# Mamba stream: the update of the stream and the skip term go from VectorE to ScalarE and to accumulating transfers issued by GpSimd

## The edit

The carried product now goes to a tile of its own, `yc`. ScalarE copies the skip term from bank 3 into `yi`, and GpSimd adds `yc` to `yi` with an accumulating transfer before the one that was there. ScalarE scales bank 5 by the root mean square into one of two new tiles `xo`, and GpSimd adds it to X with another accumulating transfer, issued at the end of the round. The routing of the second expert layer waits for the transfers of the tiles that each of its groups reads.

```diff
+        xo = [carve(D), sb("xo", [P, D])]
+        yc = sb("yc", [P, DI])
@@ route_dve, stats(g)
                 if r == 0:
                     dve.wait_ge(S(f"x_in{g}"), 16 * B)
+                else:
+                    dve.wait_ge(S("m_xout"), 16 * GT_ * (g + 1))
@@ mamba_dve
             def carried(k):
+                after(dve, "m_car", 16 * k)
                 dve.wait_ge(S("m_inter"), k + 1)
                 dve.wait_ge(S("m_ee"), k + 1)
-                dve.tensor_tensor(by_head(yi[k % 2][:, :]), by_head(across), heads(ee[:, 0:NH], HP), ALU.mult)\
+                dve.tensor_tensor(by_head(yc[:, :]), by_head(across), heads(ee[:, 0:NH], HP), ALU.mult)\
                     .then_inc(S("m_yi"), 1)
-            def skipped(k):
-                p = k % 2
-                dve.wait_ge(S("m_xdp"), k + 1)
-                dve.wait_ge(S("m_yi"), k + 1)
-                dve.tensor_tensor(yi[p][:, :], yi[p][:, :], banks[3][:, :], ALU.add).then_inc(S("m_yd"), 1)
-            def finish(k):
-                dve.wait_ge(S("m_o"), k + 1)
-                dve.wait_ge(S("m_rr"), k + 1)
-                dve.wait_ge(S("m_xm"), k + 1)
-                dve.scalar_tensor_tensor(out=Xk(k), in0=banks[5][:, 0:D], scalar=mss[:, 2:3], in1=Xk(k),
-                                         op0=ALU.mult, op1=ALU.add).then_inc(S("m_x"), 1)
@@ the loop of mamba_dve
                     carried(i)
                     weighted(i)
-                    skipped(i)
                     faded(i)
...
-                if inside(i - 1):
-                    finish(i - 1)
@@ mamba_pool
                 pool.wait_ge(S("m_ms"), k + 1)
+                after(pool, "m_x", k)
...
+            def add_out(k):
+                pool.wait_ge(S("m_x"), k + 1)
+                pool.wait_ge(S("m_xm"), k + 1)
+                pool.dma_start(Xk(k), xo[k % 2][:, :], accum_op=ALU.add).then_inc(S("m_xout"), 16)
+            def add_carried(k):
+                pool.wait_ge(S("m_yd"), k + 1)
+                pool.wait_ge(S("m_yi"), k + 1)
+                pool.dma_start(yi[k % 2][:, :], yc[:, :], accum_op=ALU.add).then_inc(S("m_car"), 16)
             def add_turned(k):
                 p = k % 2
                 pool.wait_ge(S("m_yw"), 64 * (k + 1))
-                pool.wait_ge(S("m_yd"), k + 1)
+                pool.wait_ge(S("m_car"), 16 * (k + 1))
@@ the loop of mamba_pool
             for i in range(FIRST, LAST):
+                if inside(i):
+                    add_carried(i)
                 if inside(i + 3):
                     add_choice(i + 3, 0)
...
                 if inside(i):
                     add_turned(i)
+                if inside(i - 1):
+                    add_out(i - 1)
@@ mamba_act
+            def finish(k):
+                act.wait_ge(S("m_o"), k + 1)
+                act.wait_ge(S("m_rr"), k + 1)
+                after(act, "m_xout", 16 * (k - 1))
+                act.activation(xo[k % 2][:, :], banks[5][:, 0:D], ACT.Identity, scale=mss[:, 2:3]).then_inc(S("m_x"), 1)
+            def skipped(k):
+                act.wait_ge(S("m_xdp"), k + 1)
+                after(act, "m_G", k - 1)
+                act.activation(yi[k % 2][:, :], banks[3][:, :], ACT.Copy).then_inc(S("m_yd"), 1)
@@ the loop of mamba_act
                     sums(i)
+                    skipped(i)
                     decays(i, 0)
                     decays(i, 1)
...
                     channels_bc(i + 2)
+                if inside(i - 1):
+                    finish(i - 1)
                 if inside(i + 2):
                     channels(i + 2)
```

## The program it belongs to

```python
def mamba_block(x):                                   # x is the layer-normed stream, 4 x 1024 x 256
    xn = layernorm(x) * ln_w + ln_b
    u = xn @ W_in                                     # z (512), xBC (512 + 16 + 16), dt (64 heads)
    z, xBC, dt = split(u)
    dt = softplus(dt + dt_bias)
    xBC = silu(conv1d_causal(xBC, conv_w, 4 taps) + conv_b)
    xs, Bm, Cm = split(xBC)                           # xs: 64 heads of 8
    A = -exp(A_log)
    for each token t:
        h = h * exp(dt[t] * A) + dt[t] * outer(xs[t], Bm[t])
        y[t] = h . Cm[t]
    y = y + Dp * xs                                   # the skip term
    g = y * silu(z)
    g = g * rsqrt(mean(g * g) + EPS) * rms_w
    return x + g @ W_out

x = x + 0.5 * experts(layernorm(x))
n = layernorm(x)
x = x + mamba_block(n)                                # so x + n + g @ W_out
x = x + 0.5 * experts(layernorm(x))
```

## Where the time went without the edit

| what | value |
|---|---|
| time, median of 3 | 1300.54 us |
| profiled execution, its own time | 1302.08 us |
| its span | 1300.3 us |
| granted TensorE clock, mean | 0.924 |
| busy share TensorE / VectorE / ScalarE / GpSimd | 77% / 76% / 50% / 36% |
| share of q0, the queue of GpSimd's transfers, of the 16 DMA engines | 17.6% |

### Its profile

The page is one execution under the profiler, slowest core; times in us unless marked ns, Lnnn a source line. Parts: engine busy times, 40 slices in busy tenths (PEclk is TensorE's granted clock), DMA queues, the critical chain, the costliest instruction groups (busy, mean ns, idle before and its releaser), DMA issues.

```text
span 1300.3 us, 40252 instructions
## 1 busy us (share of the span) xinstructions
PE 996.0 (77%) x14528; PEld 859.2 (66%) x14528; DVE 985.8 (76%) x3102; ACT 647.9 (50%) x1490; POOL 469.8 (36%) x497
## 2 busy tenths in 40 slices
PE   3441899999388888888888888889665429999970
PEld 3441889999366667776667776677454429999960
DVE  4976566666289999999999999999667646666658
ACT  2322455665256666665666566665322116556640
POOL 2787233333322332323322233222128743333330
PEclk9999999999689999999999999999955559999995
DMA  9556444544333344433444334432212245444449
GB/s 225 177 184 202 79 96 97 103 97 105 96 64 69 75 83 79 75 66 75 81 79 77 69 70 81 80 69 51 44 25 95 95 111 100 104 97 103 102 106 354
DMA packets 180705, 131.26 MB, mean 101 GB/s; under 512 B 112416, under 2 KB 152352, under 8 KB 180384
## 3 DMA queue, kind: packets, MB, share of 16 engines
q1 hardware_dynamic: 147488, 69.72, 23.2%
q0 software_dynamic: 27264, 53.71, 17.6%
q10 hardware_dynamic: 5760, 5.26, 1.3%
HBM read 41.34 MB, written 51.61 MB: 71 GB/s over the span
## 4 chain that ended last, share of the span: by engine, by line
DVE 35%; PE 18%; SPq 17%; issue 13%; POOL 8%; DMA 6%; ACT 3%; DVEq 0%; POOLq 0%; ACTq 0%
SPq L601 9%; DVE cv L859 8%; POOL disp L550 7%; PE bank L665 6%; PE bank L651 6%; DVE q_ L839 4%; DVE arena L924 4%; SPq L603 4%; DVE th L865 2%; PE bank L1199 2%; ACT th L1113 2%; SPq L584 2%; DVE yi L906 1%; DVE G L931 1%; DMA disp<-arena,sloti 1%
## 5 line engine op out<-in xcount | busy, mean ns | idle before, releaser
L651 PE MATMUL bank<-arena,weights 128*128 128x128 f16 x3456 | 220.8, 222 | 58.9 <-DMA arena<-disp 58.5
L651 PEld LDWEIGHTS bank<-arena,weights 128*128 x3456 | 208.4, 99 | 64.9 <-issue 61.8
L610 POOL DMA_INDIRECT ychosen<-arena,didx x144 | 139.2, 967 | 271.3 <-DVE didx L716 224.4
L724 DVE TENSOR_TENSOR arena<-arena 128x512 f32<-128x512 f32 x144 | 99.7, 692 | 154.6 <-ACT arena L686 154.6
L665 PE MATMUL bank<-weights,arena 128*128 x1728 | 211.5, 273 | 0.0
L686 ACT ACTIVATE arena<-bank 128x512 f32<-128x512 f32 x144 | 86.0, 597 | 190.6 <-PE bank L651 179.7
L665 PEld LDWEIGHTS bank<-weights,arena 128*128 128x128 f16 x1728 | 163.2, 98 | 16.4
L550 POOL DMA_INDIRECT disp<-arena,sloti x128 | 134.3, 1049 | 60.2 <-issue 35.8
L859 DVE SCALAR_TENSOR_TENSOR cv<-U,vec,cv 128x128 f32<-128x128 f32 x480 | 128.7, 347 | 0.0
L999 POOL DMA_DIRECT2D yi<-turned_y x32 | 28.9, 904 | 220.2 <-DMA turned_y<-y 212.3
L729 DVE TENSOR_TENSOR arena<-arena 128x512 f16<-128x512 f32 x144 | 99.6, 692 | 5.3 <-DVE arena L724 0.4
(11 more groups left out here) (160 smaller groups left out, 2047.1 us busy)
## 6 DMA issues: line engine op xcount, KB each, us to landing
arena<-in_w SPq DMA_DIRECT2D x16, 512.0 KB, 4.7
yg<-ychosen SPq DMA_DIRECT2D x32, 256.0 KB, 2.9
X<-yg POOLq DMA_DIRECT2D x64, 128.0 KB, 3.0
arena<-dtx SPq DMA_DIRECT2D x128, 64.0 KB, 2.0
turned_y<-y SPq DMA_DIRECT2D x128, 64.0 KB, 1.8
yi<-turned_y POOLq DMA_DIRECT2D x32, 256.0 KB, 4.1
arena<-ychosen SPq DMA_DIRECT2D x32, 256.0 KB, 5.6
X<-in_x SPq DMA_DIRECT2D x32, 128.0 KB, 4.9
```

Source lines behind the costliest of these rows:

```text
L610: pool.indirect_dma_start(ychosen, bass.IndirectOffsetOnAxis(ap=didx[:, t % NIDX:t % NIDX + 1], axis=0), ysb[t % YB][:, :], None).then_inc ...
L651: mm = pe.matmul(o, chunk(where, 2 * ("hl".index(w) * WN + c * HID + m * P), P), v, start=c == 0 and n_ == 0, stop=c == KD - 1 and n_ == 2)
L724: dve.tensor_tensor(hq[t % 2][:, :], hr[t % 2][:, :], hr[t % 2][:, :], ALU.mult).then_inc(S("hq"), 1)
```

## Timing with the edit

Faster: a run takes 2.4% less time than it did.

The changed kernel takes 1270.33 us (median of 4 runs, 1266.37 to 1273.79) against 1300.78 us of the kernel before on the same chip: a ratio of 0.9755, 95% interval 0.9736 to 0.9775, so 30.4 us less. The profiled execution took 1273.79 us, its span is 1272.0 us.

A forecast was written before the change was run, and what follows sets the result against it. The prediction took VectorE to pace the Mamba stream and TensorE to limit the gain: 1,300.5 us less 32 us in the chunks and 1 us at the stream's end gave about 1,268 us, 8 times in 10 between 1,259 and 1,286.

The forecast's parts named there:

- VectorE bounds the stream: Mamba stream: VectorE sets the pace, busy 94.0 us of 100, against TensorE 87.2, ScalarE 62.7 and GpSimd 29.7.
- What the removed instructions are worth: Each of 32 chunks on VectorE: skip addition (681 ns) and stream's update (484 ns) go, together 1.17 us a chunk.
- TensorE caps the gain: Each chunk: TensorE's waits of 0.79 and 0.71 us can shrink, saving 1.0 to 1.2 us before TensorE sets the pace.
- The sum: Whole kernel: 1,300.5 us less 32 (1.0 us in 32 chunks) and 1 at the stream's end, about 1,268 us.
- the end of the stream gives another 1 us: Stream's end: routing starts on VectorE without waiting for the last update, needing the last transfer only for its last group.
- GpSimd has room: GpSimd in each chunk: two more transfers to issue, about 1.0 us each; the normalization's power, 5 us early, starts on time.
- The feared case: GpSimd's in-order transfers delay the normalization 1.5 us in each chunk, about 1,316 us; slower by over 0.2% given 0.09.

## Looking back

### Why the prediction was right, and where its sum was not

The main cause: VectorE set the pace of the Mamba stream, and the change took two instructions out of its order at the cost of work on engines that had room. The chunk fell from 17.78 to 16.83 us. With the same two instructions simply left out and nothing put in their place it was 16.81 us, so the replacement was free to within 0.02 us a chunk. It was not free at the end of the stream, where it cost 4.6 us once.

- **That VectorE bounds the stream** was right: it was busy 94.0 us of 100 before and 93.5 after, and the chain still runs along it.
- **What the removed instructions are worth** was mis-sized. The prediction added their durations, 681 + 484 ns = 1.17 us a chunk. VectorE's instructions overlap: the next one started 0.59 and 0.40 us after their starts, 0.99 us together. With the skip addition alone moved, the chunk lost 0.56 us (kernel 1280.2 us), with the update alone moved, 0.38 us (1285.6 us); the whole change gave 0.95 us. The Trainium skill, "Perfetto Trace Analysis", section "Optimizing Scalar/DVE Operations", says that the profiled length of such an instruction holds a write acknowledgement which overlaps with the next instruction; the trace agrees (0.68 us long, 0.59 us apart).
- **That TensorE caps the gain** at 1.0 to 1.2 us a chunk, because of its waits for VectorE, was right in size and not what happened. With a further 1.3 us a chunk taken from VectorE (one tap of the convolution left out) the chunk fell only to 16.57 us, 1.21 us below the kernel before, and the chain went over to TensorE. That cap lies 0.26 us below the changed kernel; it did not bind, because VectorE's real saving ended first. The predicted 1.0 us a chunk thus came out by luck, for a reason other than the one given: 1.17 us was too much, TensorE's limit cut it to 1.0, and 0.99 us were there to be saved, nearly all of which was.
- **The sum** held: 32 us were forecast for the stream, and 27.7 us measured over its 31 distances from chunk to chunk in the profiled executions, of which the first 30 gave 29.1 us. In the medians the kernel lost 30.4 us, to 1270.3 us where 1268 was forecast.
- **That the end of the stream gives another 1 us**, because the routing need not wait for the last update, was right in its number alone. From VectorE's last write of `dtxw`, which it writes once in each chunk, to the routing's first normalization it took 1.5 us less, but the chunk ahead of that write took 1.5 us more (18.4 us in place of 16.9), so that together nothing was gained. VectorE did start the routing 0.6 us after the start of its last product with the gate, but then waited 4.5 us for a power on GpSimd. In GpSimd's order that power stands behind the last transfer into X, which waits for ScalarE. With the two instructions left out and nothing in their place, the normalization came 4.6 us sooner. Why the last chunk grew is open; in it VectorE waits longer for TensorE (5.5 us, 3.6 before).
- **That GpSimd has room** was right for the result but optimistic in detail. Its power for the normalization waited 141.5 us for VectorE in 27 chunks before and 0.7 us after: a lead of 5 us a chunk is used up, and the power now starts when GpSimd has issued the transfer in front of it. It is GpSimd's order that took the lead: the new transfer ahead of these waits for VectorE's product with the carried state, 2.4 us a chunk (66.1 us in 28). In the chunk at 660 us the power ends at 664.09 us and VectorE comes for it at 664.98 without waiting. The feared case, in which the transfers hold up the normalization, was 0.9 us away in 24 of 27 chunks and 0.2 to 0.3 us in three.

### What to carry to other kernels

Where one engine's order sets a loop, price an instruction that is to leave it by the distance from its start to the next start, not by its duration, and look at the next engine's own loop time before counting on more. Here, additions into buffers went to accumulating transfers at no cost to the chunk, since the issuing engine and what stands behind it in its order had slack. The change used that slack up: 5 us of lead on GpSimd went to 0.9 us or less, though GpSimd was busy only 48 us of 100, and of 0.72 us of TensorE's wait only 0.26 us was left to gain. Where the loop ends, look at what stands behind the last transfer in the issuing engine's order: it cost 4.6 us here.

### What the runs showed of the hardware

GpSimd's small operation on one column (L978, the first step of the root mean square) went from 363 ns to 1,872 ns on average, while the power behind it went from 1,474 to 1,142 ns. The operation now falls into the time of VectorE's convolution. The timeline of the changed kernel (start us, us, instruction):

```profile
666.63 4.02 DVE L863 SCALAR_TENSOR_TENSOR cv<-U,vec,cv 128x128 f32<-128x128 f32 x15
...
667.97 2.73 POOL L978 TENSOR_SCALAR mss<-mss 128x1 f32<-128x1 f32 x1
...
670.91 0.56 POOL L983 TENSOR_TENSOR mss<-mss,mhalf 128x1 f32<-128x1 f32 x1 [0.21 <-POOL mss L978]
...
672.39 0.47 ACT L1161 ACTIVATE arena<-bank,mss 128x256 f32<-128x256 f32 x1
```

The convolution's 15 instructions run from 666.63 to 670.65 us; the operation on GpSimd starts 1.3 us into them and ends at 670.70, as they end; the next one on GpSimd follows 0.21 us later. In 19 of the 26 chunks from 420 to 860 us it ends so, 0.05 us after the convolution, though it starts anywhere from 1.0 to 2.3 us into it: 651.87 + 2.00 = 653.87 us beside a convolution that ends at 653.82, and 684.73 + 2.80 = 687.53 beside one that ends at 687.48. In the chunk at 717 us it ran in 0.53 us, and the power after it took 3.08 us and ended 0.4 us after the convolution there. With one tap left out, so that the convolution takes 2.71 us in place of 4.02, the operation takes 958 ns on average in place of 1,985 in the same stretch, and again ends 0.05 us after the convolution in 18 of 27 chunks. With both VectorE instructions left out and nothing in their place, where this operation comes earlier, it takes 507 ns, with the update alone moved 416, with the skip addition alone moved 1,959. So it is the transfer of the carried product that moves the operation into the convolution; by the order of the program it delays the choices' transfers, which now wait 78.0 us for one another (0.7 before), and these the operation.

The Trainium skill, "SBUF — State Buffer", section "Who interferes with whom", states that a VectorE instruction with two inputs in SBUF contends with a GpSimd instruction that reads SBUF, that the pair of ports which the two share is an exclusive lock, and that the order of issue decides who blocks. The trace agrees, and shows more: behind a train of 15 such instructions GpSimd was held for the rest of the train (2.7 us), not for one instruction of 0.26 us. It cost nothing here, since the power is done at 671.47 us and ScalarE comes to use it at 672.39.
